# A layer of two attentions and two expert blocks on 8 cores: the order of steps in the second attention, and a router that waits for its banks one by one

## The chip, the cores and the metric

One Trainium2 chip, all 8 cores, one launch. Each core runs the same program on its own tokens and talks to no other core. The metric is the time of the slowest core in microseconds (us).

## What is computed

```python
x = L0_attn_a_x                                    # (2, 2048, 256), float32
x = x + attn_a(layernorm(x), ...)                  # 16 heads of 16, groups of 32 tokens, half of the heads shifted by 16
x = x + ffn(layernorm(x), ...)                     # router and 8 experts, every token through all of them
x = x + attn_b(layernorm(x), ...)                  # 16 query heads, 4 key heads, rope, window 64 and 16 meta tokens
x = x + ffn(layernorm(x), ...)                     # the same router and experts again

def attn_b(x, Wq, bq, Wkv, bkv, Wo, bo):
    q, k, v = ...                                  # projections; rope on q and k
    # for each chunk: softmax(q k^T / 4 + mask) v, over the meta tokens and the window
    return y @ Wo + bo

def ffn(x, Wg, Wu, Wd, Ga, Gb, Ua, Ub, Da, Db, Wr, temperature):
    weights = _router_weights(x, Wr, temperature)  # (b, t, 8)
    gate = x @ Wg[e] (+ x @ Ga[e] @ Gb[e] for e < 2)
    up = x @ Wu[e] (+ x @ Ua[e] @ Ub[e] for e < 2)
    out = (silu(gate) * up) @ Wd[e] (+ the same through Da, Db for e < 2)
    return sum over e of weights[:, e] * out[e]
```

## The kernel before

Each core holds 5 tiles of 128 tokens: tile 0 is the halo of tokens that lie ahead of its own 512, tiles 1 to 4 are its own. Four stages follow each other: attention A ("aa"), experts 1 ("f1"), attention B ("ab" is its projection, "at" the attention itself), experts 2 ("f2"). Each engine has its own instruction list, in the order in which the stage functions write it, and semaphores tie them together. So an engine's order is fixed by hand, and an instruction that waits holds back all that stands behind it on its engine.

**Experts.** A stage runs over two blocks of tiles, and each block over 16 steps (expert by half of its hidden width). Step n has a gate product and an up product on TensorE (`pair`, 12 matmuls), SiLU on ScalarE, a product on VectorE (L1093), a rounded copy `mid_hi` on ScalarE (L1019), the remainder `mid_lo` on VectorE (L1108), and two steps later the down product on TensorE (`down`) and the weighted addition to x on VectorE (`add_unit`, L1077). The router of block 1 (`router_b`) is worked out during block 0. In f1 the low-rank products of the first two experts are also made during block 0, in the two banks `misc_ps`: six products, alternating between the banks, each added to its weights on VectorE by `dve_merge` (L444) at steps 2, 3, 5, 6, 8 and 9. The router of block 1 then needs the same banks for its transposes (L241), bank 0 at step 9 and bank 1 at step 10.

**Attention B.** Projections of tiles 0 to 2 are made during f1, those of tiles 3 and 4 (`late_a`, `late_b`) at the start of the stage. The attention runs over 8 units u = 2 i + j (own tile i, half of the heads j). Unit u goes: q parts (ScalarE `split_hi`, GpSimd `split_lo` L1481), TensorE `transpose_q`, ScalarE copy of qT and of the key window (L1512, with L1517 for the meta keys of the first units), TensorE `scores` (mask L1747, then L1754), VectorE `find_max` L1661 and `subtract` L1671, ScalarE `exps` L1609, VectorE `sum_up` (L1682, and the reciprocal L1687), GpSimd `normalize` L1568, TensorE `transpose_p`, ScalarE `save_pT` L1603, TensorE `weigh_values` L1790. After both units of a tile: VectorE `save_yT` L1695, TensorE `output` (L1803 for the bias, L1805), VectorE `residual` L1701. Step u of TensorE's loop issues scores(u+2), weigh_values(u-1), transpose_q(u+3) and transpose_p(u+1); step u of VectorE's loop find_max, subtract(u+2) and sum_up(u+1). `s_ps` has one buffer: scores(u) wait for the subtraction of unit u-1.

After the loop come the last tiles' outputs and the router of f2's first block (`router`, tiles 1 and 2): VectorE statistics L198, GpSimd `pool_scale` L210 and L212, VectorE `dve_normalize` L219, TensorE transposes L241, ScalarE `act_hi` L248, VectorE `dve_lo` L253, TensorE `pe_logits` L263, then `first_pair` (the gate and up product of f2's step 0) and `pe_logits_back` L277.

Of the kernel before, what the change touches and what calls it, by code (L numbers as in the profile page):

```python
# [855 lines left out]
def experts(nc, keep, t, spans, banks, blocks, routers, before, out=None, attn_b=None, io=None, pieces=None, tail=None, clear=()):  # L856
# [191 lines left out]
    def vector(dve):  # L1048
# [36 lines left out]
        for b in range(len(blocks)):  # L1085
            cols = columns(b)
            late = (5 if pieces else 2) if b == 0 else 0
            for s in range(S):
# [16 lines left out]
                elif s == 1:  # L1105
# [38 lines left out]
    def tensor(pe):  # L1144
# [19 lines left out]
        for b in range(len(blocks)):  # L1164
            late = (5 if pieces else 2) if b == 0 else 0
            for s in range(S):
                n = b * S + s
                if n:
                    pair(pe, n)
                if n == 2 and blocks[0][1]:  # L1170

                    pe.wait_ge(pad_set, 2 * MIDS)
# [6 lines left out]
                if b < LAST:  # L1179
# [242 lines left out]
def attend_b(nc, keep, t, spans, proj, router, before, first_pair):  # L1422
# [19 lines left out]
    r_sum = t.sb("r_sum", [P, N])  # L1442
# [94 lines left out]

    def sync(sp):
# [24 lines left out]
    def gpsimd(pool):  # L1563
        def normalize(u):
            s = u % RING

            pool.wait_ge(r_ready, u + 1)
            pool.tensor_tensor(probs[s][:], probs[s][:], r_sum[:].unsqueeze(2).to_broadcast([P, N, KEYS]),  # L1568
                               ALU.mult).then_inc(p_ready, 1)

        def step(i, j):
# [15 lines left out]
        router.pool_scale()  # L1587

    def scalar(act):
# [21 lines left out]
        def step(i, j):  # L1611
# [8 lines left out]
            if u >= 1 and u + 2 == NU - 1:  # L1620

                exps(u + 2)
            save_pT(u, j)
# [6 lines left out]
            if has(u, 4):  # L1630
                window(act, i + 2, j, u + 4)

# [3 lines left out]
        save_qT(1, 1)  # L1636
        meta_and_window(act, 1)
# [4 lines left out]
        split_hi(act, 1, 1, 3)  # L1642
# [6 lines left out]
        act.activation(keep["warmed"][:], keep["idle"][:, 0:1], ACT.Silu)  # L1649
        router.act_hi(0)  # L1650
        router.act_logits()

    def vector(dve):
# [21 lines left out]
        def sum_up(u):  # L1675
# [13 lines left out]
        def save_yT(i):  # L1689

            dve.wait_ge(o_ready, i * U + U)
            if i >= 1:

                dve.wait_ge(wo_ready, i)
            dve.tensor_copy(yT[:].rearrange("p r c t -> p c r t"),  # L1695
                            yT_ps[:, 0:YW].rearrange("p (c r t) -> p c r t", r=RH, t=CHUNK)).then_inc(yT_saved, 1)

        def residual(i):

            dve.wait_ge(wo_ready, i + 1)  # L1700
            dve.tensor_tensor(x_sb[:, FIRST_OWN + i, :], x_sb[:, FIRST_OWN + i, :], wo_ps[:, 0:D], ALU.add).then_inc(x_added, 1)  # L1701

        def step(i, j):
# [3 lines left out]
            if j == 1 and i >= 2:  # L1707
                residual(i - 2)
# [5 lines left out]
            if has(u, 1):  # L1714
                sum_up(u + 1)

# [3 lines left out]
        subtract(0)  # L1720
        proj.dve_cos(late_a)
        sum_up(0)
        find_max(1)
        subtract(1)
# [3 lines left out]

        dve.wait_ge(x_added, router.n)
        router.dve_statistics()  # L1730
        router.dve_normalize()
        residual(OWN_TILES - 2)
        save_yT(OWN_TILES - 1)
        router.dve_lo(0)
        residual(OWN_TILES - 1)

    def tensor(pe):
# [57 lines left out]
        def output(i, half):  # L1795
            if half == 0:
                if i == 0:

                    pe.wait_ge(proj.qkv_saved, TILES)
                else:  # L1800

                    pe.wait_ge(x_added, i)
                pe.matmul(wo_ps[:, 0:D], proj.ones[:], proj.bo[:], start=True, stop=False)  # L1803
                pe.wait_ge(yT_saved, i + 1)
            ins = pe.matmul(wo_ps[:, 0:D], yT[:, half].rearrange("p c t -> p (c t)"), proj.wo[:, half, :],  # L1805
                            start=False, stop=(half == 1))
            if half:
                ins.then_inc(wo_ready, 1)

# [240 lines left out]
```

## Time and profile before

| | us |
|---|---|
| median of the 2 runs | 301.29 (298.56 and 304.03) |
| the profiled execution | 297.77 |
| its span on the slowest core (core 1) | 295.9 |
| spans of the 8 cores | 291.1 to 295.9 |
| TensorE busy on that core | 264.2 (89%) |
| VectorE, ScalarE, GpSimd busy | 177.4, 119.6, 88.6 |
| mean granted TensorE clock, core by core | 0.939 to 0.951 |

The spans leave out some 1.9 us ahead of the first and behind the last instruction (297.77 less 295.9). f1 runs on core 1 from about 62 to 164 us, attention B from 164 to 216, f2 to the end. A granted clock of 1.00 is TensorE's upper level (2.4 GHz), 0.50 the lower one (1.2 GHz).

### The profile page before, as it was taken

What the parts mean: (1) busy time and instruction counts of PE and PEld (TensorE: products, weight loads), DVE (VectorE), ACT (ScalarE), POOL (GpSimd) and SP (SyncE); (2) the same over time, 40 slices, a digit from 0 to 9 for tenths busy, and PEclk for the clock granted to TensorE, in tenths of its full rate; (3) what the DMA queues carried; (4) which work ended last, traced back from release to release, by engine and by line L of the source; (5) the groups of instructions that cost most, each with busy time, mean ns of one, the idle gap of its engine ahead of it and who ended that gap; (6) DMA issues with size and microseconds to landing.
All of it is one profiled execution on the core that took longest, in us unless ns stands there. A gap on an engine that the chain in (4) does not pass through costs nothing.

```text
span 295.9 us, 7305 instructions; the slowest of 8 cores (291.1 to 295.9 us)
## 1 busy us (share of the span) xinstructions
PE 264.2 (89%) x2847; PEld 229.2 (77%) x2847; DVE 177.4 (60%) x456; ACT 119.6 (40%) x310; POOL 88.6 (30%) x169
## 2 busy tenths in 40 slices
PE   8689895789999799999999777988898999999992
PEld 3356664669899799999999545876688999999991
DVE  3515537626876364785557689578357755765552
ACT  2537522224433142323435736675442334333330
POOL 0476826106223110510225265364332105000000
PEclk9799977759999799999999897799999999999999
DMA  6995510005000000000002102000000000000001
GB/s 182 299 314 164 168 56 2 4 2 171 0 2 1 0 2 0 2 0 3 0 3 44 27 0 55 0 3 3 2 0 2 0 2 0 19 21 1 2 0 35
DMA packets 8017, 11.80 MB, mean 40 GB/s; under 512 B 1165, under 2 KB 3886, under 8 KB 7984
## 3 DMA queue, kind: packets, MB, share of 16 engines
q1 hardware_dynamic: 7260, 11.22, 12.6%
q8 instruction: 22, 0.36, 0.5%
q10 hardware_dynamic: 724, 0.13, 0.3%
q14 instruction: 11, 0.09, 0.1%
HBM read 9.90 MB, written 0.52 MB: 35 GB/s over the span
## 4 chain that ended last, share of the span: by engine, by line
PE 71%; DVE 14%; issue 5%; ACT 3%; POOL 3%; DMA 2%; DVEq 0%; POOLq 0%; ACTq 0%
PE f_out_ps L914 15%; PE f_gate_ps L914 15%; PE f_up_ps L914 15%; PE aa_qkv_ps L769 5%; PE f_misc_ps L1332 2%; PE at_yT_ps L1790 2%; PE aa_s_ps L784 2%; PE at_pT_ps L1767 2%; DMA keep_x<-in_x 2%; PE aa_att_ps L797 1%; ACT at_probsT L1603 1%; DVE f_up_ps L1093 1%; DVE keep_x L1077 1%; PE aa_att_ps L806 1%; DVE at_neg_max L1661 1%
## 5 line engine op out<-in xcount | busy, mean ns | idle before, releaser
L1019 ACT CAST f_mid_hi<-f_up_ps 128x256 fp32r<-128x256 f32 (+1 forms) x64 | 25.2, 393 | 68.4 <-DVE f_up_ps L1093 68.4
L1093 DVE TENSOR_TENSOR f_up_ps<-f_up_ps,f_silu 128x256 f32<-128x256 f32 (+1 forms) x64 | 29.1, 454 | 31.9 <-PE f_up_ps L914 30.5
L914 PE MATMUL f_out_ps<-keep_w_hi,f_mid_hi 128*128 128x256 f32 x144 | 41.5, 288 | 2.5 <-DVE f_mid_lo L1108 2.0
L1108 DVE TENSOR_TENSOR f_mid_lo<-f_up_ps,f_mid_hi 128x256 fp32r<-128x256 f32 (+1 forms) x64 | 28.6, 447 | 24.5 <-ACT f_mid_hi L1019 24.4
L1014 ACT ACTIVATE f_silu<-f_gate_ps 128x256 f32<-128x256 f32 (+1 forms) x64 | 25.9, 404 | 40.3 <-PE f_gate_ps L914 40.0
L421 POOL TENSOR_TENSOR keep_w_lo<-aa_stage,keep_w_hi 128x512 fp32r<-128x512 f32 x24 | 30.1, 1276 | 38.3 <-ACT keep_w_hi L416 38.3
L914 PE MATMUL f_out_ps<-keep_w_lo,f_mid_hi 128*128 128x256 f32 x144 | 40.8, 283 | 0.0
L914 PE MATMUL f_out_ps<-keep_w_hi,f_mid_lo 128*128 128x256 f32 x144 | 40.3, 280 | 0.0
L1077 DVE SCALAR_TENSOR_TENSOR keep_x<-f_out_ps,keep_w_fin,keep_x 128x256 f32<-128x256 f32 x72 | 33.5, 475 | 2.5 <-issue 1.8
L914 PEld LDWEIGHTS f_out_ps<-keep_w_hi,f_mid_hi 128*128 128x128 f32 x144 | 27.2, 189 | 4.2 <-DVE f_mid_lo L1108 3.9
L914 PEld LDWEIGHTS f_out_ps<-keep_w_lo,f_mid_hi 128*128 128x128 f32 x144 | 27.2, 189 | 0.0
L914 PEld LDWEIGHTS f_out_ps<-keep_w_hi,f_mid_lo 128*128 128x128 f32 x144 | 27.2, 189 | 0.0
L914 PE MATMUL f_gate_ps<-keep_xT_hi,keep_w_hi 128*128 128x352 f32 (+1 forms) x64 | 20.9, 327 | 0.0
L914 PE MATMUL f_up_ps<-keep_xT_hi,keep_w_lo 128*128 128x352 f32 (+1 forms) x64 | 20.1, 314 | 0.0
L914 PE MATMUL f_up_ps<-keep_xT_hi,keep_w_hi 128*128 128x352 f32 (+1 forms) x64 | 20.1, 313 | 0.0
L914 PE MATMUL f_up_ps<-keep_xT_lo,keep_w_hi 128*128 128x352 f32 (+1 forms) x64 | 20.0, 313 | 0.0
L914 PE MATMUL f_gate_ps<-keep_xT_hi,keep_w_lo 128*128 128x352 f32 (+1 forms) x64 | 19.9, 312 | 0.0
L914 PE MATMUL f_gate_ps<-keep_xT_lo,keep_w_hi 128*128 128x352 f32 (+1 forms) x64 | 19.9, 312 | 0.0
L914 PE MATMUL f_gate_ps<-f_xT_hi,keep_w_hi 128*128 128x256 f32 x64 | 19.3, 301 | 0.0
L914 PE MATMUL f_up_ps<-f_xT_hi,keep_w_lo 128*128 128x256 f32 x64 | 18.2, 284 | 0.0
L914 PE MATMUL f_up_ps<-f_xT_hi,keep_w_hi 128*128 128x256 f32 x64 | 18.1, 283 | 0.0
L914 PE MATMUL f_gate_ps<-f_xT_lo,keep_w_hi 128*128 128x256 f32 x64 | 18.1, 283 | 0.0
(216 smaller groups left out, 622.3 us busy)
## 6 DMA issues: line engine op xcount, KB each, us to landing
aa_stage<-in_pieces SPq DMA_DIRECT2D x8, 768.0 KB, 9.4
aa_wa<-in_wa SPq DMA_DIRECT2D x1, 768.0 KB, 7.9
out<-keep_x SPq DMA_DIRECT2D x4, 128.0 KB, 1.8
keep_x<-in_x SPq DMA_DIRECT2D x1, 384.0 KB, 5.2
aa_lowA<-in_lowA SPq DMA_DIRECT2D x1, 384.0 KB, 14.6
aa_lowB<-in_lowB SPq DMA_DIRECT2D x1, 384.0 KB, 14.9
ab_w<-in_wb SPq DMA_DIRECT2D x1, 384.0 KB, 3.5
at_vw<-ab_v SPq DMA_DIRECT2D x4, 96.0 KB, 2.6
```

Of the source, the lines that this page charges most:

```text
L421: pool.tensor_tensor(self.keep["w_lo"][:, p, :], self.place(p)[:, 0, :], self.keep["w_hi"][:, p, :].bitcast(F32), ALU.subtract).then_inc(s ...
L769: ins = pe.matmul(o, xT[:, c, a:a + P], wa[:, s, c, :], start=False, stop=(c == DC - 1))
L784: ins = pe.matmul(s_ps[s][g, c * w:(c + 1) * w], qT[g, c, :], kT[g, c].rearrange("p h j -> p (h j)"), start=False, stop=(c == PAIRS - 1))
L914: ins = pe.matmul(out_ap, a, b, start=(n == 1), stop=(n == 3 * len(pairs)))
L1014: act.activation(silu[k][:, cols], gate_ps[k][:, cols], ACT.Silu).then_inc(silu_done, 1)
L1019: act.copy(mid_hi[s % MIDS][:, cols], up_ps[k][:, cols]).then_inc(hi_done, 1)
L1077: ins = dve.scalar_tensor_tensor(xs, out_ps[half][:, k, :], w, xs, ALU.mult, ALU.add)
L1093: dve.tensor_tensor(up_ps[k][:, cols], up_ps[k][:, cols], silu[k][:, cols], ALU.mult).then_inc(mid_done, 1)
L1108: dve.tensor_tensor(mid_lo[s % MIDS][:, cols], up_ps[k][:, cols], mid_hi[s % MIDS][:, cols].bitcast(F32), ALU.subtract).then_inc(lo_done, 1)
L1332: ins = pe.matmul(self.qkv_ps[:, 0:QKV_B], self.xT[i % 2][:, c, :], self.w[:, c, :], start=(c == 0), stop=(c == DC - 1))
L1767: ins = pe.transpose(pT_ps[0:KEYS, n * P:(n + 1) * P], probs[s][:, n, :], ident[:])
L1790: ins = pe.matmul(yT_ps[q:q + VPAD, c * w:(c + 1) * w], vw[0:KEYS, i, c, j * M + m, :], probsT[j][0:KEYS, m * CHUNKS + c, half * w:(half + ...
```

## The change

In f1, TensorE's wait for all six merges ahead of the first router transposes becomes a wait for five there, and one for the sixth ahead of the second transposes.

In attention B:
- TensorE: scores(1) come before the projections of both late tiles, not between them. `output(i)` is issued whole in step (i+1, 1); before, its second half came a step later. At the end, weigh_values(6) and the router's transposes stand ahead of transpose_p(7); then come output(2), the logits, f2's first pair and the logits' way back, and only then weigh_values(7). output(3) is issued in f2, behind its second pair.
- VectorE: find_max(1) and subtract(1) come before the cosine products of `late_a`. `residual(i-1)` ends step (i, 1), a step pair earlier than before. The router's statistics end step 5, its normalization follows sum_up(7) in step 6, `dve_lo` is in step 7. save_yT(3) and residual(3) are issued in f2, behind `mid_lo` of its steps 0 and 1.
- `r_sum` gets a second buffer, so that a reciprocal waits for the normalization two units back.
- GpSimd: split_lo(3) comes first; pool_scale comes after normalize(6).
- ScalarE: split_hi(3) moves ahead of the meta keys of unit 1; the load of the SiLU table moves to step 5, act_hi ahead of the last save_pT.

```diff
@@ experts, tensor @@
+                if n == 1:
+                    before["pe_rest"](pe)
...
-                    if pieces and s == 4 + late:
-                        pe.wait_ge(pieces.low_added, MERGED)
+                    if pieces and s in (4 + late, 5 + late):
+                        pe.wait_ge(pieces.low_added, MERGED - 1 + s - (4 + late))
                     if s == 4 + late:
                         router_b.pe_transposes(0)
@@ experts, vector: behind mid_lo @@
+                if n < 2:
+                    before["dve_rest"][n](dve)
@@ attend_b, gpsimd @@
+            if u == NU - 3:
+                router.pool_scale()
+        split_lo(pool, 1, 1, 3)
         proj.pool_sin(late_a)
         normalize(0)
-        split_lo(pool, 1, 1, 3)
         proj.pool_sin(late_b)
         proj.pool_lo(late_a)
         run(step)
-        router.pool_scale()
@@ attend_b, scalar @@
+            if u == NU - 1:
+                router.act_hi(0)
             save_pT(u, j)
...
+            if u == NU - 3:
+                act.activation(keep["warmed"][:], keep["idle"][:, 0:1], ACT.Silu)
...
         save_qT(1, 1)
+        split_hi(act, 1, 1, 3)
         meta_and_window(act, 1)
...
         exps(0)
-        split_hi(act, 1, 1, 3)
         window(act, 1, 0, 2)
@@ attend_b, vector @@
-            if u >= 1:
-                dve.wait_ge(p_ready, u)
-            dve.reciprocal(r_sum[:], sums[:]).then_inc(r_ready, 1)
+            if u >= 2:
+                dve.wait_ge(p_ready, u - 1)
+            dve.reciprocal(r_sum[u % 2][:], sums[:]).then_inc(r_ready, 1)
...
             if j == 1 and i >= 1:
                 save_yT(i - 1)
-            if j == 1 and i >= 2:
-                residual(i - 2)
...
             if has(u, 1):
                 sum_up(u + 1)
+            if u == NU - 2:
+                router.dve_normalize()
+            if u == NU - 1:
+                router.dve_lo(0)
+            if j == 1 and i >= 1:
+                residual(i - 1)
+            if u == NU - 3:
+                dve.wait_ge(x_added, router.n)
+                router.dve_statistics()
...
         subtract(0)
+        find_max(1)
+        subtract(1)
         proj.dve_cos(late_a)
         sum_up(0)
-        find_max(1)
-        subtract(1)
@@ attend_b, tensor @@
+            if u >= 1:
+                weigh_values(u - 1)
+            if u == NU - 1:
+                pe.wait_ge(proj.kT_saved, TILES)
+                router.pe_transposes(0)
             if not has(u, 1):
                 transpose_p(u)
-            if u >= 1:
-                weigh_values(u - 1)
...
-            if j == 0 and i >= 2:
-                output(i - 2, 1)
             if j == 1 and i >= 1:
-                output(i - 1, 0)
+                output(i - 1)
...
+        scores(1, 1, True)
         proj.pe_project(late_a)
-        scores(1, 1, True)
         proj.pe_project(late_b)
         run(step)
-        weigh_values(NU - 1)
-        output(OWN_TILES - 2, 1)
-        pe.wait_ge(proj.kT_saved, TILES)
-        router.pe_transposes(0)
-        output(OWN_TILES - 1, 0)
-        output(OWN_TILES - 1, 1)
         router.pe_logits()
         first_pair(pe)
         router.pe_logits_back()
+        weigh_values(NU - 1)
...
+        pe_rest=lambda pe: output(OWN_TILES - 1), dve_rest=(lambda dve: save_yT(OWN_TILES - 1), last_residual))
```

## Rows read from the trace of the kernel before

**Rows 1.** The page, core 1: engine, busy us (share of the span), instructions.
```profile
PE 264.2 (89%) x2847; PEld 229.2 (77%) x2847; DVE 177.4 (60%) x456; ACT 119.6 (40%) x310; POOL 88.6 (30%) x169
```

**Rows 2.** The waits, core 1: who waited for whom, total us, times, longest.
```profile
PEld f_misc_ps L241 <- DVE aa_stage L444: 2.2, 1, 2.2
```

**Rows 3.** The timeline of f1 near 97 us: start, us, engine, line, operation.
```profile
96.00 0.68 DVE L444 TENSOR_TENSOR aa_stage<-aa_stage,f_misc_ps 128x512 f32<-128x512 f32 x1
...
98.63 0.67 DVE L444 TENSOR_TENSOR aa_stage<-aa_stage,f_misc_ps 128x512 f32<-128x512 f32 x1
99.36 0.20 PEld L241 LDWEIGHTS f_misc_ps<-keep_ident,f_xn 128*128 128x128 f32 x2 [2.22 <-DVE aa_stage L444]
```

**Rows 4.** Two-microsecond windows behind it: busy us (count) by engine, granted clock, DMA.
```profile
98.00:100.00 2.00, 0.64 (x5) 0.64 (x6) 1.31 (x3) 0.29 (x1) 1.27 (x1) 0.98 0.00 0
100.00:102.00 2.00, 2.00 (x8) 2.00 (x8) 0.00 (x0) 0.46 (x1) 0.00 (x0) 0.50 0.00 0
102.00:104.00 2.00, 2.00 (x12) 2.00 (x12) 0.53 (x1) 0.20 (x1) 0.00 (x0) 0.67 0.00 0
```

**Rows 5.** The timeline of attention B, 164 to 190 us.
```profile
164.41 0.11 PEld L1747 LDWEIGHTS at_s_ps<-ab_mask,keep_ident_bf 128*128 128x128 bf16 x2 [0.41 <-ACT at_keys L1517]
...
170.10 0.39 ACT L1491 CAST at_q_parts<-ab_q 128x256 fp32r<-128x256 f32 x1
...
171.54 0.56 DVE L1342 TENSOR_TENSOR ab_qkv<-f_misc_ps,ab_bias 128x384 f32<-128x384 f32 x1 [2.87 <-PE f_misc_ps L1332]
...
172.54 1.08 DVE L1682 TENSOR_REDUCE at_sums<-at_probs 128x8 f32<-128x896 f32 x1
...
173.77 1.10 DVE L1661 TENSOR_REDUCE at_neg_max<-at_s_ps 128x4 f32<-128x448 f32 x2
173.94 1.68 POOL L1568 TENSOR_TENSOR at_probs<-at_probs,at_r_sum 128x896 f32<-128x896 f32 x1 [0.30 <-DVE at_r_sum L1687]
...
175.58 0.87 POOL L1481 TENSOR_TENSOR at_q_parts<-ab_q,at_q_parts 128x128 fp32r<-128x128 f32 x2
...
176.48 1.17 POOL L1357 TENSOR_TENSOR ab_by_sin<-ab_qkv,ab_rope 128x320 f32<-128x320 f32 x1
176.85 1.09 DVE L1369 TENSOR_TENSOR ab_q<-ab_by_cos,ab_by_sin 128x256 f32<-128x256 f32 x1
...
181.29 1.01 ACT L1603 COPY at_probsT<-at_pT_ps 112x1024 f32<-112x1024 f32 x1
...
182.34 1.92 PE L1790 MATMUL at_yT_ps<-at_probsT,at_vw 112*32 112x64 f32 x32 [1.13 <-ACT at_probsT L1603]
...
189.06 1.16 DVE L1661 TENSOR_REDUCE at_neg_max<-at_s_ps 128x4 f32<-128x448 f32 x2 [3.58 <-PE at_s_ps L1754]
```

**Rows 6.** A window of the same stage, columns as in rows 4.
```profile
182.00:184.00 2.00, 1.66 (x32) 1.66 (x32) 2.00 (x5) 0.98 (x5) 1.74 (x2) 0.50 0.37 95
```

**Rows 7.** The timeline at step 4: the second half of an output.
```profile
198.79 0.30 PEld L1805 LDWEIGHTS at_wo_ps<-ab_wo,at_yT 128*128 128x128 f32 x2
```

**Rows 8.** The timeline of the end of attention B and the start of f2.
```profile
205.35 1.08 DVE L1682 TENSOR_REDUCE at_sums<-at_probs 128x8 f32<-128x896 f32 x1
...
208.56 0.75 DVE L198 BATCH_NORM_STATS2 keep_r_stats<-keep_x 128x6 f32<-128x256 f32 x2
...
210.79 0.74 DVE L219 TENSOR_SCALAR f_xn<-keep_x,keep_r_mv,keep_r_rstd 128x256 f32<-128x256 f32 x2 [1.08 <-POOL keep_r_rstd L212]
...
211.86 1.28 ACT L1649 ACT_TABLE_LOAD   x1
...
216.42 0.19 PEld L914 LDWEIGHTS f_gate_ps<-keep_xT_hi,keep_w_hi 128*128 128x128 f32 x1
...
218.59 0.19 PEld L914 LDWEIGHTS f_gate_ps<-keep_xT_hi,keep_w_hi 128*128 128x128 f32 x1
...
224.14 0.22 POOL L353 TENSOR_TENSOR keep_r_mask<-keep_r_first,keep_r_none 128x16 f32<-128x16 f32 x1
...
227.54 0.39 PE L914 MATMUL f_out_ps<-keep_w_hi,f_mid_hi 128*128 128x256 f32 x1 [1.20 <-DVE f_mid_lo L1108]
```

More of the change, by code:

```diff
@@ L1441, in attend_b @@
     sums = t.sb("sums", [P, N])
-    r_sum = t.sb("r_sum", [P, N])
+    r_sum = [t.sb(f"r_sum{s}", [P, N]) for s in range(2)]
     yT = t.sb("yT", [P, RH, CHUNKS, CHUNK])
@@ L1536, in head_pe, with save_yT, residual, output @@
         transpose_q(pe, s)
+    def save_yT(i):
+        dve = nc.vector
+        dve.wait_ge(o_ready, i * U + U)
+        if i >= 1:
+            dve.wait_ge(wo_ready, i)
+        dve.tensor_copy(yT[:].rearrange("p r c t -> p c r t"),
+                        yT_ps[:, 0:YW].rearrange("p (c r t) -> p c r t", r=RH, t=CHUNK)).then_inc(yT_saved, 1)
+    def residual(i):
+        dve = nc.vector
+        dve.wait_ge(wo_ready, i + 1)
+        dve.tensor_tensor(x_sb[:, FIRST_OWN + i, :], x_sb[:, FIRST_OWN + i, :], wo_ps[:, 0:D], ALU.add).then_inc(x_added, 1)
+    def output(i):
+        pe = nc.tensor
+        if i == 0:
+            pe.wait_ge(proj.qkv_saved, TILES)
+        else:
+            pe.wait_ge(x_added, i)
+        pe.matmul(wo_ps[:, 0:D], proj.ones[:], proj.bo[:], start=True, stop=False)
+        pe.wait_ge(yT_saved, i + 1)
+        for half in range(2):
+            ins = pe.matmul(wo_ps[:, 0:D], yT[:, half].rearrange("p c t -> p (c t)"), proj.wo[:, half, :],
+                            start=False, stop=(half == 1))
+        ins.then_inc(wo_ready, 1)
+    def last_residual(dve):
+        residual(OWN_TILES - 1)
+        dve.wait_ge(x_added, OWN_TILES)
     def sync(sp):
@@ L1567, in normalize @@
             pool.wait_ge(r_ready, u + 1)
-            pool.tensor_tensor(probs[s][:], probs[s][:], r_sum[:].unsqueeze(2).to_broadcast([P, N, KEYS]),
+            pool.tensor_tensor(probs[s][:], probs[s][:], r_sum[u % 2][:].unsqueeze(2).to_broadcast([P, N, KEYS]),
                                ALU.mult).then_inc(p_ready, 1)
@@ L1648, in scalar @@
         run(step)
-        act.activation(keep["warmed"][:], keep["idle"][:, 0:1], ACT.Silu)
-        router.act_hi(0)
         router.act_logits()
@@ L1683, in sum_up @@
             dve.wait_ge(sum_ready, u + 1)
-            if u >= 1:
-                dve.wait_ge(p_ready, u)
-            dve.reciprocal(r_sum[:], sums[:]).then_inc(r_ready, 1)
[L1689 to L1701, printed above, removed]
+            if u >= 2:
+                dve.wait_ge(p_ready, u - 1)
+            dve.reciprocal(r_sum[u % 2][:], sums[:]).then_inc(r_ready, 1)
         def step(i, j):
@@ L1727, in vector @@
         run(step)
[L1729 to L1735, printed above, removed]
     def tensor(pe):
@@ L1793, in weigh_values @@
             ins.then_inc(o_ready, 1)
[L1795 to L1808, printed above, removed]
         def step(i, j):
@@ L1903, in build @@
     f1_before = dict(x_added=a_done["x_added"], second_pair=lambda pe: pe.wait_ge(a_done["shift_ready"], TILES),
-                     first_down=lambda pe: None)
+                     first_down=lambda pe: None, pe_rest=lambda pe: None, dve_rest=(lambda dve: None,) * 2)
     b_head = Head(lambda s: later["head"].pe(s), lambda: later["head"].act(), lambda u: later["head"].pool(u))
@@ L1921, in free_outputs @@
         pe.wait_ge(b_done["yT_saved"], OWN_TILES)
-    f2_before = dict(second_pair=lambda pe: pe.wait_ge(b_done["pT_saved"], 2 * OWN_TILES), first_down=free_outputs)
+    f2_before = dict(second_pair=lambda pe: pe.wait_ge(b_done["pT_saved"], 2 * OWN_TILES), first_down=free_outputs, pe_rest=b_done["pe_rest"], dve_rest=b_done["dve_rest"])
     brief = Span(proj.brief, over_a.at)
```

2 lines of the change are left out of this document (1 added, 1 removed).

## The prediction

> **What bounds the kernel now.** I read the page first, then the waits, then the timeline and the windows of the two places that the diff touches. TensorE is busy 89% of the span and no other engine over 60% [rows 1], so an edit pays where TensorE stands idle, or runs at its lower level, with the path to the end going through it. The diff touches three such places on core 1.
>
> First, in f1 TensorE's weight loads stand still for 2.2 us until the last merge is done [rows 2]. The fifth merge (bank 0) ends at 96.68, the sixth (bank 1) at 99.30, and the first transposes follow at 99.36, although they write bank 0 [rows 3]. Behind this hole the granted clock is at 1.2 GHz for some three us [rows 4].
>
> Second, attention B's start. From 171.5 to 185 us VectorE is the busy one; then it idles 3.58 us for scores(4), because TensorE works through weigh_values(0), two sets of transposes and transpose_p(1) at the lower level [rows 5, 6]. So there the path goes save_pT(0) (ends 182.30), weigh_values(0), scores(4) (just ahead of 189.06), and VectorE's own length matters less than when save_pT(0) comes.
>
> Third, the end of attention B. From sum_up(7) at 205.35 to f2's first weight load at 216.42 everything is a chain across engines, and in f2 TensorE stands once more, 1.2 us until 227.54, for a `mid_lo` that is late because VectorE waited for the router's mask (ready at 224.36) [rows 8].
>
> **The change, part by part.** Minus is faster; all against the profiled execution (297.77 us, span 295.9).
>
> *Bank by bank (f1).* With the fifth merge done at 96.68, bank 0 is free before TensorE asks for it at 97.14 (99.36 less 2.22), so the whole 2.22 us go [rows 3]. The second wait stands a step later: between lie the transposes, one pair and one down product, some 3.4 us of work, so TensorE asks at about 100.6, when the sixth merge (99.30) is long in. The lower level goes with the hole: clock shortfall times width over rows 4 is 0.02 x 2 + 0.50 x 2 + 0.33 x 2 = 1.7 us of TensorE work lost, and TensorE is busy 2.00 of 2.00 there [rows 4]. TensorE is the path from there on, so both arrive at the end: -3.9. Least: the hole alone, -2.2, if another place brings the lower level on. I take -3.9.
>
> *Start of attention B.* ScalarE's split_hi(3) costs 0.39 [rows 5] and now stands ahead of the meta keys for which the first scores wait (0.41 at 164.41) [rows 5]: +0.4 for all that follows. GpSimd's split_lo(3) (0.87, now at 175.58) moves into GpSimd's idle time near 167 [rows 5]. scores(1) now run right behind the late tiles' transposes, about 169.2 to 171.0 at the lower level, the projection of late_a behind them to about 172.9 instead of 171.5. VectorE's idle 2.87 us ahead of the biased projection [rows 5] partly fills with find_max(1) and subtract(1) (1.10 and about as much, so 2.25): they run 171.1 to 173.35. Then come the cosine products (about 1.1, from the gap between 171.54 and 172.54), and sum_up(0) starts at about 174.5 instead of 172.54 [rows 5]. normalize(0) follows 1.40 behind sum_up's start (173.94 less 172.54): 175.9 to 177.6, before 173.94 to 175.62. Next on GpSimd is the sine product of late_b (1.17, with its copies 1.7) without split_lo in front: it starts near 177.65 instead of 176.48, and the key remainders of late_a end near 180.0 instead of 179.1. Everything up to save_pT(0) hangs in ScalarE's queue behind the key transposes made from these: save_pT(0) starts near 182.2 instead of 181.29 [rows 5]. That early unit 1 is worth nothing here: its exps are ready three us sooner, and no engine on the path asks for them. Sum: +0.9 at weigh_values(0). Some of it comes back, since TensorE's lower level does not move with it and scores(4) then end at the upper one: I take +0.7. Bounds: -0.5 (VectorE's order saves that much in find_max(2), which would be right if save_pT(0) held its place) and +1.5.
>
> *The steps.* The half output of step 4 (two weight loads, 0.3) lay between weigh_values(3) and scores(7) where TensorE didn't pause [rows 7]: -0.3. Its other places, the residuals' new places and the second `r_sum` lie in idle time of their engines: 0.
>
> *The end.* With scores(7) at 201.45 (0.3 earlier), VectorE goes: find_max, subtract(7) to 203.7, sum_up(6) to 204.95, residual(1) 0.45, statistics and aggregates 1.2, so 206.6; sum_up(7), 1.08 and the reciprocal [rows 8], to 207.95, which is 0.65 later than now (207.31); normalization of x 0.74 [rows 8] to 208.75; save_yT(2) to 209.15. The rstd is ready before (206.6 and 1.1 of GpSimd). TensorE: transpose_p(6) to 207.85, then weigh_values(6), which by the bank of yT waits for save_yT(2): 209.2 to 210.3. Router transposes to 210.9, transpose_p(7) (normalize(7) ends 209.8) to 211.8, output(2) 0.75, logits 0.45: first pair at 212.95 instead of 216.42 [rows 8], -3.5. The SiLU table's 1.28 us [rows 8] fall between save_pT(5) and save_pT(6), where ScalarE idles 2.7. Work is given back: weigh_values(7) (1.05) ahead of the second pair, which starts at 215.95 instead of 218.59; output(3) (0.75) behind it: the third pair at -1.9. VectorE's added save_yT(3) (0.4) and residual(3) (0.45) sit ahead of the router's exponentials, which come 2.05 earlier all the same. The mask, known 3.5 earlier, is no longer waited for, which gives 0.5 more: the weights start 2.55 before the present 224.40, and with them the `mid_lo` for which TensorE stands until 227.54 [rows 8]. That stall is set by VectorE in both kernels, so the end's worth is -2.55 with the steps' -0.3 in it, or -2.25 by itself. Bounds: -1.3 and -2.6.
>
> Here a rule bears against the change. dve_normalize (0.74 for two, in one-input form) will run beside GpSimd's normalize(7); in the present trace it never runs beside GpSimd. A VectorE product of two inputs from SBUF, begun beside a running GpSimd product, took 1.09 and ended at 177.94, just behind that product's 177.65 [rows 5]; the sum over probabilities at 205.35, one input, kept its 1.08 beside normalize(6) [rows 8]. The Trainium skill, "SBUF — State Buffer", section "Who interferes with whom", says that tensor_scalar too can enter a two-port mode and then block against GpSimd for a whole instruction. With two inputs the trace agrees; of a tensor_scalar beside GpSimd it shows nothing. What that would do stands below as a rival.
>
> Sum: -3.9 + 0.7 - 0.3 - 2.25 = -5.75, so 297.77 - 5.75 = 292.0, which is 0.981 of the time. The two runs shown spread from 298.56 to 304.03. On their median the same ratio gives 295.6, on the lower one 292.8. I name 295.0, since the next runs may fall as these did.
>
> **The rivals.**
> 1. *The lower level comes at the end as well.* TensorE now has a new hole from 207.85 to 209.2, 1.35 us with sparse work around it. Holes of 1.1 to 2.2 us went ahead of the lower level in f1 and at 182 [rows 4, 6]; others of 1.2 near 205 and 209 did not. One stretch as in rows 4 costs 1.7: sum -4.0, 293.7 profiled, 297 on the median.
> 2. *dve_normalize waits for normalize(7)*, until 209.8: save_yT(2) and weigh_values(6) come 1.05 later, sum -4.7, 293.1 profiled.
> 3. *Attention's start gains instead of losing.* If weigh_values(0) to scores(4) ran at the upper level (now 6.7 us from 182.34 to 189.0, 1.92 of them weigh_values(0) [rows 5]; a third of it, some 2.2, would go), the sum is -7.9 at most; 289.9 to 291 profiled. For it: unit 1's earlier scores fill TensorE's hole at 174 to 175.5. Against it: the hole at 181 to 183, ahead of the fall, grows.
> 4. *The wait only moves.* The weights of the last two experts hang on the sixth merge by way of ScalarE and GpSimd (a rounding of 0.6 and a product of 1.3). By my count they are ready about 0.9 before the pair that needs them comes. If TensorE waited there for its 2.2, and the clock fell too, f1 gives nothing: sum -1.9, 295.9 profiled.
> 5. *Slower than before: the lower level stays on through attention B.* The place is 182 to 216, where TensorE's matmuls are small and the hole ahead grows by 0.9. Each us at 1.2 GHz loses half a us where TensorE is the path. It decides from 11.5 us of additional lower level (half of it eats 5.75); over the 26 us from 190 to 216 it costs up to 13, sum +7, 305 profiled. Against it: in the present trace the clock comes back with this same work.
>
> **How the numbers follow.** About 2% (6 us) is what a measurement of this kernel tells from no change. Chances: forecast 0.48 (-4.8 to -6.6), rival 1 0.15, rival 2 0.08, rival 3 0.16, rival 4 0.07, rival 5 0.03, the rest 0.03 for two of them together. Over 2% faster hold rival 3 and the half of the forecast's band beyond -6, with the ends of the bounds: 0.39. Slower by over 2%: 0.03. The remainder, 0.58, is within. For the range: the ratios of rivals 3 and 1 on bases from 298.56 to 301.29 reach from 290 to 298; what the base itself may do widens it to 289.8 to 299.2.
>
> **What would show it.** In f1: no wait of L241 for L444, and clock 1.00 through the window at 100 us. In attention B: sum_up(0) about 2 us later against the first scores, save_pT(0) about 0.9 later by the stage's clock, VectorE still idle some 3.5 ahead of find_max(4). At the end: f2's first pair about 3.5 earlier than now relative to scores(7) plus 0.3, weigh_values(7) behind it, the third pair 1.9 earlier, TensorE's stall of 1.2 at f2's third down product still there. Wrong would make me: a fresh lower-level stretch behind 209, attention's start shortened, or a stall in f1 at the seventh expert's pair.

## The result, and the profile after

The changed kernel takes 293.79 us (median of 11 runs), the kernel before, measured beside it, 304.36 (10 runs). On both sides some runs fell in a slower state, in which the cores of one die are granted a lower clock, so the ratio is formed from the other runs alone. It is 0.9835, 95% interval [0.9778, 0.9892]: 1.65% faster, clear of no difference. The profiled execution took 293.09 us (before 297.77), its slowest core (core 6) 291.3 (before 295.9).

The page of the changed kernel, core 6, answers to [rows 1]: a core 4.6 us shorter with the same counts of instructions; TensorE's busy time fell by 1.8 us and VectorE's grew by 1.8, of which 1.44 are the router's normalization at the end (below).

```profile
PE 262.4 (90%) x2847; PEld 228.3 (78%) x2847; DVE 179.2 (62%) x456; ACT 119.9 (41%) x310; POOL 88.7 (30%) x169
```

**Where the time went.** The cores' spans differ by several us by what happens before f1, so I cut each core's trace at the same instructions and took the medians over the 8 cores (us, one execution each). The cuts are f1's first SiLU; f1's first router transposes (the weight load of [rows 2]); attention B's first scores (their mask's weight load); weigh_values(0); scores(7); the router's logits; the end.

| kernel | SiLU to transposes | to first scores | to weigh_values(0) | to scores(7) | to logits | to end | SiLU to end |
|---|---|---|---|---|---|---|---|
| before | 35.05 | 65.1 | 17.85 | 18.25 | 15.4 | 79.9 | 231.5 |
| changed | 32.6 | 63.85 | 19.1 | 15.8 | 14.7 | 80.8 | 227.45 |

By stages: the banks -3.7 in the first two columns, attention B's start and steps -1.2, its end -0.7, f2 +0.9. Medians of stages do not add up: these make -4.7, while the last column says -4.05. The means over the 8 cores add up: -3.55, -0.8, -0.8 and +1.0, together -4.1. Entries carry an error of up to 0.1, since some starts were read to a tenth.

*f1.* The timeline of the changed kernel, core 6, answers to [rows 3]. The first transposes now stand 0.41 us behind the fifth merge's end (96.04 + 0.68), with no bracket of idle time behind them, and the sixth merge starts 1.5 us after them.

```profile
96.04 0.68 DVE L444 TENSOR_TENSOR aa_stage<-aa_stage,f_misc_ps 128x512 f32<-128x512 f32 x1
...
97.13 0.24 PEld L241 LDWEIGHTS f_misc_ps<-keep_ident,f_xn 128*128 128x128 f32 x2
...
98.67 0.68 DVE L444 TENSOR_TENSOR aa_stage<-aa_stage,f_misc_ps 128x512 f32<-128x512 f32 x1
```

Its windows, columns as in [rows 4]: the granted clock stays at 1.00 where it read 0.50 and 0.67.

```profile
98.00:100.00 2.00, 2.00 (x16) 2.00 (x15) 1.71 (x4) 0.79 (x2) 1.30 (x1) 1.00 0.00 0
100.00:102.00 2.00, 2.00 (x18) 2.00 (x17) 1.48 (x5) 1.25 (x3) 0.47 (x1) 1.00 0.00 0
102.00:104.00 2.00, 2.00 (x16) 2.00 (x16) 0.86 (x2) 0.69 (x2) 0.82 (x1) 1.00 0.04 8
```

*The start of attention B.* The timeline of core 6, against [rows 5]:

```profile
160.97 0.11 PEld L1775 LDWEIGHTS at_s_ps<-ab_mask,keep_ident_bf 128*128 128x128 bf16 x2 [0.74 <-ACT at_keys L1521]
...
170.83 1.08 DVE L1724 TENSOR_REDUCE at_sums<-at_probs 128x8 f32<-128x896 f32 x1
...
178.90 1.00 ACT L1643 COPY at_probsT<-at_pT_ps 112x1024 f32<-112x1024 f32 x1
...
179.96 1.09 PE L1818 MATMUL at_yT_ps<-at_probsT,at_vw 112*32 112x64 f32 x32 [1.13 <-ACT at_probsT L1643]
...
183.72 1.16 DVE L1703 TENSOR_REDUCE at_neg_max<-at_s_ps 128x4 f32<-128x448 f32 x2 [0.62 <-PE at_s_ps L1782]
```

Counted from the first scores (at 160.97, before at 164.41), sum_up(0) comes after 9.86 us (8.13 before), save_pT(0) after 17.93 (16.88), but find_max(4) after 22.75 (24.65), and VectorE's 3.58 us in front of it have shrunk to 0.62. weigh_values(0) takes 1.09 us, not 1.92: it runs at the upper level. The windows say why: the lower level now comes at 165 us, and has ended before weigh_values(0); before, it came twice, near 168 and again at 182 [rows 6]. Core 6 is one of five cores of this execution with that picture; on the other three (2, 3 and 5) a further stretch at the lower level began 1.0 to 1.1 us behind weigh_values(0), and they took 1.1 us longer from there to scores(7).

```profile
164.00:166.00 2.00, 1.49 (x8) 0.55 (x8) 1.17 (x3) 1.18 (x3) 0.00 (x0) 0.70 0.00 0
166.00:168.00 2.00, 2.00 (x10) 1.59 (x11) 1.03 (x2) 1.57 (x6) 0.00 (x0) 0.50 0.00 0
...
172.00:174.00 2.00, 2.00 (x5) 0.58 (x3) 0.68 (x2) 0.00 (x0) 1.68 (x1) 0.50 0.00 0
174.00:176.00 2.00, 2.00 (x17) 1.80 (x17) 1.97 (x5) 0.27 (x2) 1.67 (x3) 0.74 0.00 0
176.00:178.00 2.00, 1.57 (x10) 0.80 (x8) 2.00 (x5) 1.96 (x9) 0.61 (x3) 1.00 0.22 49
...
182.00:184.00 2.00, 1.86 (x23) 1.34 (x23) 1.34 (x3) 1.72 (x4) 0.82 (x1) 1.00 0.01 3
```

*The end.* The timeline of core 6, against [rows 8]:

```profile
200.46 1.68 POOL L1607 TENSOR_TENSOR at_probs<-at_probs,at_r_sum 128x896 f32<-128x896 f32 x1 [2.21 <-DVE at_r_sum L1729]
...
200.71 0.75 DVE L198 BATCH_NORM_STATS2 keep_r_stats<-keep_x 128x6 f32<-128x256 f32 x2
...
201.34 1.28 ACT L1675 ACT_TABLE_LOAD   x1
...
203.11 2.18 DVE L219 TENSOR_SCALAR f_xn<-keep_x,keep_r_mv,keep_r_rstd 128x256 f32<-128x256 f32 x2
203.14 1.68 POOL L1607 TENSOR_TENSOR at_probs<-at_probs,at_r_sum 128x896 f32<-128x896 f32 x1
203.51 1.01 ACT L1643 COPY at_probsT<-at_pT_ps 112x1024 f32<-112x1024 f32 x1 [0.68 <-PE at_pT_ps L1795]
205.22 0.41 DVE L1549 COPY at_yT<-at_yT_ps 128x256 f32<-128x256 f32 x1
205.70 1.70 PEld L1818 LDWEIGHTS at_yT_ps<-at_probsT,at_vw 112*32 112x32 f32 x32 [2.47 <-issue]
205.73 1.92 PE L1818 MATMUL at_yT_ps<-at_probsT,at_vw 112*32 112x64 f32 x32 [2.25 <-DVE at_yT L1549]
...
211.05 0.19 PEld L914 LDWEIGHTS f_gate_ps<-keep_xT_hi,keep_w_hi 128*128 128x128 f32 x1
...
222.87 0.39 PE L914 MATMUL f_out_ps<-keep_w_hi,f_mid_hi 128*128 128x256 f32 x1 [0.26 <-DVE f_mid_lo L1108]
```

The router's normalization (two instructions) took 0.74 before and takes 2.18 here, beside GpSimd's normalize(7). save_yT(2) stands behind it, weigh_values(6) behind that, and TensorE stands idle for 2.47 us (the hole). It then works at the lower level, as the windows of core 6 show:

```profile
204.00:205.00 1.00, 0.00 (x0) 0.00 (x0) 1.00 (x2) 0.52 (x1) 0.82 (x1) 1.00 0.00 0
205.00:206.00 1.00, 0.27 (x7) 0.30 (x9) 0.63 (x2) 0.00 (x0) 0.00 (x0) 0.89 0.00 0
206.00:207.00 1.00, 1.00 (x24) 1.00 (x22) 0.00 (x0) 0.00 (x0) 0.00 (x0) 0.50 0.00 0
...
208.00:209.00 1.00, 1.00 (x7) 1.00 (x6) 0.00 (x0) 0.27 (x1) 0.00 (x0) 0.50 0.00 0
209.00:210.00 1.00, 1.00 (x9) 1.00 (x8) 0.65 (x1) 0.41 (x2) 0.00 (x0) 0.91 0.00 0
```

Core 1 of the same execution has the same hole (2.46) but no lower level behind it; scores(7) to the logits took 13.1 us there, against 14.7. So the clock costs 1.6 at the end, and the difference of two cores is a first measure of it. Core 0 had a stretch of twice the length there and took 15.9.

### The profile page after: what moved, and what is told of

It is laid out like the page before. It is cut to its first block, busy times and chain, and to the rows that moved or that the text cites. A ratio compares the mean times of both kernels' runs of the same rounds, so it can differ in the third digit from the quotient of the medians.

```text
span 291.3 us, 7305 instructions; the slowest of 8 cores (285.7 to 291.3 us)
## 1 busy us (share of the span) xinstructions
PE 262.4 (90%) x2847; PEld 228.3 (78%) x2847; DVE 179.2 (62%) x456; ACT 119.9 (41%) x310; POOL 88.7 (30%) x169
## 3 DMA queue, kind: packets, MB, share of 16 engines
q1 hardware_dynamic: 7260, 11.22, 12.8%
## 4 chain that ended last, share of the span: by engine, by line
PE 72%; DVE 13%; issue 5%; POOL 3%; ACT 3%; DMA 1%; DVEq 0%; ACTq 0%; POOLq 0%
PE f_gate_ps L914 16%; PE f_out_ps L914 16%; PE f_up_ps L914 15%; PE aa_qkv_ps L769 5%; PE f_misc_ps L1336 3%; PE aa_s_ps L784 2%; POOL at_probs L1607 2%; PE aa_att_ps L797 2%; DMA keep_x<-in_x 1%; PE at_yT_ps L1818 1%; DVE at_sums L1724 1%; DVE f_up_ps L1093 1%; PE aa_att_ps L806 1%; PE f_misc_ps L434 1%; PE aa_qkv_ps L767 1%
## 5 line engine op out<-in xcount | busy, mean ns | idle before, releaser
L914 PE MATMUL f_up_ps<-f_xT_hi,keep_w_hi 128*128 128x256 f32 x64 | 18.1, 283 | 0.0
L914 PE MATMUL f_gate_ps<-f_xT_lo,keep_w_hi 128*128 128x256 f32 x64 | 18.1, 283 | 0.0
## 6 DMA issues: line engine op xcount, KB each, us to landing
aa_lowB<-in_lowB SPq DMA_DIRECT2D x1, 384.0 KB, 15.8
```

Of the source, the lines that this page charges most:

```text
L914: ins = pe.matmul(out_ap, a, b, start=(n == 1), stop=(n == 3 * len(pairs)))
```

## The experiments

All ratios are to the kernel before, run on the same chip. The table gives the same cuts as above (medians of 8 cores); the last column counts the cores with a stretch at the lower level between scores(7) and the logits.

| kernel | SiLU to transposes | to first scores | to weigh_values(0) | to scores(7) | to logits | to end | SiLU to end | cores |
|---|---|---|---|---|---|---|---|---|
| changed, first run | 32.6 | 63.85 | 19.1 | 15.8 | 14.7 | 80.8 | 227.45 | 7 |
| changed, again | 32.4 | 63.8 | 19.15 | 16.85 | 14.7 | 80.8 | 227.1 | 6 |
| banks only | 32.4 | 63.6 | 17.85 | 18.15 | 15.4 | 79.9 | 227.1 | 0 |
| attention only | 35.2 | 65.3 | 19.2 | 15.8 | 14.5 | 80.8 | 230.85 | 6 |
| save first | 32.7 | 63.9 | 19.1 | 15.8 | 12.05 | 80.8 | 224.45 | 0 |
| hole filled | 32.8 | 63.8 | 19.05 | 15.8 | 13.1 | 80.8 | 225.4 | 0 |
| normalization ahead | 32.5 | 63.9 | 19.1 | 16.35 | 12.8 | 80.8 | 225.55 | 0 |
| start as before | 32.55 | 63.5 | 17.9 | 17.9 | 13.15 | 80.8 | 225.95 | 2 |
| start filled | 32.75 | 63.8 | 17.3 | 17.0 | 14.7 | 80.8 | 226.3 | 8 |
| save first, start as before | 32.5 | 63.55 | 17.9 | 18.0 | 12.0 | 80.8 | 224.8 | 0 |
| save first, start filled | 32.65 | 63.85 | 17.25 | 17.15 | 12.1 | 80.8 | 224.25 | 0 |

**1. Banks only**: the kernel before with the one edit of f1.

```diff
-                    if pieces and s == 4 + late:
-                        pe.wait_ge(pieces.low_added, MERGED)
+                    if pieces and s in (4 + late, 5 + late):
+                        pe.wait_ge(pieces.low_added, MERGED - 1 + s - (4 + late))
```

> The kernel before with the two bank waits of f1 alone. Theory of the prediction: 2.2 us of wait and 1.7 us of lost clock go, and both arrive at the end: the span behind f1's start is 3.9 us shorter (3.5 to 4.1), attention B and f2 unchanged. Rival (the later stages give it back, since they meet the clock in another phase): f1 is 3.9 shorter but attention B gets 1 to 3 us longer, so the whole gains 1 to 3.

Measured: 292.82 against 297.5 us, ratio 0.9844 [0.9790, 0.9898]. From the first SiLU to the end -4.4, somewhat beyond the 3.5 to 4.1 expected; up to attention B's first scores -4.15 (by the means of the cores -3.95, the other 0.4 coming in attention B, where two cores spent half as long at the lower level ahead of scores(7)). The waits of this kernel have no row of L241 for L444 any more, and its windows at 98 to 104 us have the clock at 1.00:

```profile
100.00:102.00 2.00, 2.00 (x18) 2.00 (x17) 1.48 (x4) 1.25 (x3) 0.30 (x1) 1.00 0.00 0
```

The one edit of f1 gives, within the intervals, what the whole change gives.

**2. Attention only**: the changed kernel with the single wait of before in f1 (the diff above, reversed).

> The changed kernel with before's single wait in f1, so the edits of attention B alone. If the parts add, the ratio to before is 0.995 to 1.000 (what the measured 0.9835 leaves beside the 3.9 us of f1, some 1.3%), and from the last scores to the router's logits it takes 14.5 to 15 us against 15.4. Rival (the two parts work through one another by the clock): faster by over 1% or slower than before.

Measured: 297.16 us, ratio 1.0013 [0.9984, 1.0042]. The wait is back, word for word as in [rows 2]:

```profile
PEld f_misc_ps L241 <- DVE aa_stage L444: 2.2, 1, 2.2
```

The ratio lies just above the 0.995 to 1.000 expected, and the end takes 14.5 as expected. All that the change does in attention B and f2 comes to nothing that can be measured in the whole time. By stages it is -1.1 from the first scores to scores(7), -0.9 from there to the logits, +0.9 in f2 (where weigh_values(7) and output(3) are done now) and +0.35 ahead of the first scores; from the first SiLU to the end -0.65 in this one execution. That would be a ratio of 0.998, just below the interval, so the ten runs don't confirm it.

**3. Save first**: the changed kernel with save_yT(2) issued ahead of the router's normalization.

```diff
-            if j == 1 and i >= 1:
+            if j == 1 and 1 <= i < OWN_TILES - 1:
                 save_yT(i - 1)
...
             if u == NU - 2:
+                save_yT(OWN_TILES - 2)
                 router.dve_normalize()
```

> The changed kernel with the copy of yT for tile 2 ahead of the router's normalization on VectorE, so weigh_values(6) no longer waits for the blocked normalization. Theory (the end lost its gain to that block, and to the clock that fell through the hole it makes): the hole ahead of weigh_values(6) shrinks by some 1.2 us to about 1.1, the lower level behind it goes on most cores, and last scores to logits drops from 14.7 to 11.9 to 13.5 us. Rival (the path goes through the router's normalization itself, not through weigh_values(6)): under 0.5 us.

Measured: 291.94 us, ratio 0.9819 [0.9784, 0.9855]; scores(7) to the logits 12.05 us. The timeline of its core 2:

```profile
204.86 0.38 DVE L1549 COPY at_yT<-at_yT_ps 128x256 f32<-128x256 f32 x1
205.02 1.68 POOL L1607 TENSOR_TENSOR at_probs<-at_probs,at_r_sum 128x896 f32<-128x896 f32 x1
205.16 2.02 DVE L219 TENSOR_SCALAR f_xn<-keep_x,keep_r_mv,keep_r_rstd 128x256 f32<-128x256 f32 x2
205.39 1.01 ACT L1643 COPY at_probsT<-at_pT_ps 112x1024 f32<-112x1024 f32 x1 [0.68 <-PE at_pT_ps L1796]
206.52 0.95 PEld L1819 LDWEIGHTS at_yT_ps<-at_probsT,at_vw 112*32 112x32 f32 x32 [1.41 <-issue]
```

The normalization is blocked as before (2.02) and now costs nothing, since weigh_values(6) doesn't stand behind it. What weigh_values(6) waits for now is its operand, which save_pT(6) has written by 206.40. The lower level is gone on all eight cores, although a hole of 1.41 us remains.

**4. Hole filled**: the changed kernel with nine matmuls whose result nobody reads, put into TensorE's hole ahead of weigh_values(6). The block stays.

```diff
+            if u == NU - 1:
+                pe.wait_ge(shift_ready, NU * M)
+                spin(pe, keep, s_ps[:, 0, :], 9)
             if u >= 1:
                 weigh_values(u - 1)
```

> The changed kernel with nine idle matmuls (zeros, 512 columns, into the free scores bank; they take no part in the result) in the hole ahead of weigh_values(6). The wait stays, only TensorE's idleness goes. Theory (the fallen clock costs 1.6 us there): the granted clock stays 1.00 near 202 to 209 on all cores and last scores to logits drops from 14.7 to 13.1 us. Rival (the lower level comes from the sparse work ahead of the hole, or costs nothing on the path): 14.4 or more.

Measured: 291.98 us, ratio 0.9822 [0.9787, 0.9857]; scores(7) to the logits 13.1 on all eight cores, no lower level there. The timeline of its core 7 has the block and no hole to speak of:

```profile
203.21 2.19 DVE L219 TENSOR_SCALAR f_xn<-keep_x,keep_r_mv,keep_r_rstd 128x256 f32<-128x256 f32 x2
203.24 1.68 POOL L1607 TENSOR_TENSOR at_probs<-at_probs,at_r_sum 128x896 f32<-128x896 f32 x1
...
203.41 2.11 PE L123 MATMUL at_s_ps<-keep_idle 128*128 128x512 bf16 x9
...
205.83 1.09 PE L1818 MATMUL at_yT_ps<-at_probsT,at_vw 112*32 112x64 f32 x32 [0.31 <-issue]
```

Runs 3 and 4 split the end. 14.7 - 13.1 = 1.6 us is the clock; 13.1 - 12.05 = 1.05 is the block by itself. It is less than the 1.44 by which the normalization grew, because save_pT(6), which ends at 204.52 on core 6 of the changed kernel, would have kept weigh_values(6) back for the rest.

**5. Normalization ahead**: run 3, and the normalization also issued ahead of sum_up(7), when GpSimd doesn't work on normalize(7) yet. A single execution.

```diff
-            if has(u, 1):
-                sum_up(u + 1)
             if u == NU - 2:
+                save_yT(OWN_TILES - 2)
                 router.dve_normalize()
+            if has(u, 1):
+                sum_up(u + 1)
```

> As the run with the copy of yT first, and the router's normalization also ahead of sum_up(7), so that it doesn't run beside GpSimd's normalize(7). Theory (GpSimd's running product holds it up): its two instructions take 0.74 to 0.80 us together again, not 2.18; last scores to logits 12.3 to 13.0, since normalize(7) comes 0.8 later. Rival (the 2.18 have another cause, such as its inputs): they stay over 1.5.

Measured: 291.99 us (the save's own edit as in run 3). The timeline of its core 0 shows the same two instructions at 0.74 again, with GpSimd's product only behind them:

```profile
203.14 0.70 POOL L212 TENSOR_TENSOR keep_r_rstd<-keep_r_ve,keep_minus_half 128x2 f32<-128x2 f32 x1
...
203.88 0.74 DVE L219 TENSOR_SCALAR f_xn<-keep_x,keep_r_mv,keep_r_rstd 128x256 f32<-128x256 f32 x2 [0.18 <-POOL keep_r_rstd L212]
...
204.53 1.08 DVE L1724 TENSOR_REDUCE at_sums<-at_probs 128x8 f32<-128x896 f32 x1
...
205.92 1.68 POOL L1607 TENSOR_TENSOR at_probs<-at_probs,at_r_sum 128x896 f32<-128x896 f32 x1 [2.08 <-DVE at_r_sum L1729]
```

This is the test of the mechanism, and it excludes the rival: the inputs are the same, and only GpSimd's product is gone from beside them. Over all eight cores the longest single one of these instructions is 0.411 to 0.415 us here; it was 1.857 to 1.865 in the changed kernel's first execution, and 1.859 to 1.867 on every core of run 2 and of the repetition. As a version it is no better than run 3 (12.8 against 12.05): sum_up(7) and normalize(7), now late, hold transpose_p(7).

**6. Start as before**: the changed kernel with the order of before at attention B's start on all four engines (here VectorE's and TensorE's part; split_hi(3) and split_lo(3) go back likewise).

```diff
         subtract(0)
-        find_max(1)
-        subtract(1)
         proj.dve_cos(late_a)
         sum_up(0)
+        find_max(1)
+        subtract(1)
...
-        scores(1, 1, True)
         proj.pe_project(late_a)
+        scores(1, 1, True)
```

> The changed kernel with the start of attention B in the order of before (scores(1) between the projections, maximum and subtraction of unit 1 behind the sum of unit 0, split parts of unit 3 at their old places). The prediction put the new start at a loss of 0.7 us. The stages measured since say otherwise: first to last scores took 36.1 before and 34.9 to 36.1 after. Theory (the new start gains, because the lower clock ends ahead of weigh_values(0)): first to last scores 35.5 to 36.1 here, with the lower level back between weigh_values(0) and scores(4). Rival (the prediction's account): 34.2 or less.

Measured: 294.36 us, ratio 0.9892 [0.9819, 0.9966]. First scores to scores(7) takes 35.8 us (17.9 + 17.9) against 34.9 and 36.0 in the two executions of the changed kernel, with 0.3 less ahead of it. That is the number that the theory named, and the rival's 34.2 or less falls. But the gain of the new start, which the theory drew from it, does not stand: from f1's transposes to scores(7) the mean over the cores is 99.0 here against 99.0 and 99.3 in the changed kernel's two executions. So the moved start is worth nothing, within the spread. What it changes is where the lower level falls: here again twice (near 164 and 176 us), and on only two of eight cores a third time at the end, although the block is there (1.864). That makes it 1.5 shorter in the stages (225.95 against 227.45), of which the whole run shows nothing.

**7. Start filled**: the changed kernel with 4, 2 and 2 matmuls whose result nobody reads, ahead of the late tiles' transposes and projections.

```diff
+        spin(pe, keep, yT_ps[:], 4)
         proj.pe_transpose_x(late_a)
+        spin(pe, keep, yT_ps[:], 2)
         proj.pe_transpose_x(late_b)
         scores(1, 1, True)
         proj.pe_project(late_a)
+        spin(pe, keep, yT_ps[:], 2)
         proj.pe_project(late_b)
```

> The changed kernel with eight idle matmuls (4, 2 and 2; zeros into the bank of yT, no part of the result) in TensorE's holes at the start of attention B. Theory A (the ten us of lower level there lie on the path): the granted clock there is 1.00 for most of the ten us and first scores to weigh_values(0) drops from 19.1 to 17.5 or less. Theory B (VectorE and GpSimd set that stretch, not TensorE): 18.6 to 19.3 whatever the clock does.

Measured: 294.07 us, ratio 0.9863 [0.9822, 0.9904]. Theory A holds for its stretch: the one with 5.1 us lost, which began 3 to 4 us behind the first scores, is gone, and weigh_values(0) comes 1.8 earlier (17.3). But a stretch then stands at 171 to 183 (scores(7) 1.2 later by it), and one at the end on all eight cores. From first scores to scores(7) that makes 34.3, which is 0.6 below the changed kernel's first execution and 1.7 below its second. The whole time, 0.9863, is no better than the changed kernel's 0.9835 and 0.9872.

**8. Save first, start as before**, the edits of runs 3 and 6 together.

> The changed kernel with save_yT(2) ahead of the router's normalization (as in the save-first run) and the start of attention B in the order of before. Theory (the move of the start is worth nothing in itself, the save-first end does not need it): by the stages of the two single runs 32.6 + 63.5 + 35.8 + 12.05 + 80.8 = 224.75 us from f1's first SiLU to the end, 0.3 more than save-first alone, so the time is within 0.5 us of it (about 292). Rival (the order of the start decides where the lower clock level comes later): a stretch of lower level falls at the end of attention B, scores(7) to the router's logits takes 13.7 or more instead of 12.05, and the whole is 226.4 or more.

Measured: 291.74 against 298.2 us, ratio 0.9774 [0.9735, 0.9812]; stages 224.8 as expected, none of the eight cores with a lower level at the end. The rival, that the start's order brings it there, falls.

**9. Save first, start filled**, the edits of runs 3 and 7 together.

> The changed kernel with save_yT(2) ahead of the router's normalization and the eight idle matmuls at the start of attention B. Theory (the gains add): first scores to scores(7) 34.3 us as with the filled start, scores(7) to the logits 12.05 as with save-first, whole from f1's first SiLU 223.5, that is 1 us below save-first alone, about 291 us of time. Rival (lost clock is only moved: with the start filled a stretch of lower level comes at the end, as it did on seven of eight cores in the filled-start run): scores(7) to the logits 13.7, whole 225.1, that is 0.7 above save-first alone.

Measured: 291.49 us, ratio 0.9768 [0.9723, 0.9812], the lowest here, though not clear of run 8. No lower level at the end, against the rival; from the first SiLU to the end 224.25, only 0.2 below run 3 where 1 was expected: first scores to scores(7) takes 34.4 in the median as expected, but on three of eight cores weigh_values(0) to scores(7) took 18.0 to 18.1 in place of 17.0, with 3.4 us of clock lost, nearly all of it behind weigh_values(0).

**10. The changed kernel again**, beside runs 8 and 9.

> The changed kernel itself, unaltered, on the same chip as the two combinations. Both theories: the ratio to the kernel before is that of its first measurement, 0.978 to 0.989; scores(7) to the logits 14.7 us on most cores, 13.1 where no lower level comes there. The theory that the end as it stands costs 2.65 us (1.05 by the blocked normalization, 1.6 by the clock) expects save-first to lie 0.7 to 1 per cent below it in the span of the median core.

Measured: 294.08 us, ratio 0.9872 [0.9837, 0.9907]. Scores(7) to the logits is 14.7 on six cores and 13.1 on the two without the lower level, as in the first execution. The intervals of runs 8 and 9 lie below this one's: one copy moved ahead of the normalization, with the start as before or filled, is worth 1% on top of the change. Neither start gained in the whole time by itself (runs 6 and 7), which leaves the gain to the copy. The copy alone (run 3) has an interval that overlaps this one's, so its own 1% rests on the stages: 12.05 us on every core where the changed kernel takes 14.7 on most.

## Why the prediction came out as it did

Right: the direction, and that f1's wait is the bulk. Wrong: the term of the end, the account of attention B's start, and the chances. They put 0.58 on a difference within 2%, on the ground that about 2% is what a measurement of this kernel tells from no change. The measured 1.65% lies within 2%, but its own interval is only 0.6% to either side, so it stands clear of no difference. (Of the band from -4.8 to -6.6 a third lies beyond -6, not half, so by the prediction's own numbers the 0.39 on over 2% should have been nearer 0.32.)

*Bank by bank, -3.9.* Right, in hole and clock. In run 1 it is -2.65 up to the transposes and -1.5 behind them, -4.15 together, or -3.95 by the means of the cores; in the changed kernel -2.45 and -1.25, the latter with some 0.3 of attention's later start in it. The wait only moving to the seventh expert (rival 4) has no trace.

*Start of attention B, +0.7, and steps, -0.3.* The delays were seen rightly: against the first scores, sum_up(0) comes 1.73 later (about 2 forecast) and save_pT(0) 1.05 later (0.9 forecast), and the first scores themselves some 0.3 later in run 2 than before (0.4 forecast). What failed is the sentence that the lower level does not move with it. It moved ahead of weigh_values(0), so that on core 6 this and scores(4) ran at 1.00; find_max(4) came 1.9 earlier, and VectorE's idle 3.5 us, which I said would stay, shrank to 0.62. This is rival 3's mechanism, but on five of eight cores only, and on three in the repetition; on the others a further stretch at the lower level follows weigh_values(0). Against run 1, which has the same f1, the medians of the stages from the transposes to scores(7) say 98.75 - 99.6 = -0.85 in the first execution and +0.2 in the repetition, where +0.4 was forecast. The means over the cores say -0.1 and +0.2. So the two terms together come to about nothing.

*The end, -2.25.* This is the step that failed: it took the router's normalization at 0.74 and let save_yT(2) and weigh_values(6) follow at once, at the upper level. In the stages it reads 12.2 us from scores(7) to the logits, and 80.85 behind them. The second was right (80.8), by another route than I gave: I let TensorE's stall of 1.20 at f2's third down product stay, and it fell to 0.26, which pays for half of the 1.8 us of work given back there. The first is 14.7 in place of 12.2, so that the end gave -0.7 + 0.9 = +0.2. With the copy moved out of the way it takes 12.05 (run 3), so the chain was counted rightly but for two additions.

First, the normalization was blocked by normalize(7): 1.05, as rival 2 priced it, with a chance of 0.08. The agreement to the hundredth is luck. Rival 2 let the normalization end with GpSimd's product and everything behind it come that much later; in fact it grew by 1.44, and save_pT(6) would have kept weigh_values(6) back for 0.4 of that. Second, the lower level came behind the hole: 1.6 (run 4), as rival 1 priced it (1.7), with 0.15. But rival 1's own condition, a hole of 1.35, brought nothing: run 3 has one of 1.41 and no lower level behind it. It took the hole of 2.47 that the block made. I had given the two together next to nothing, though the first lengthens the hole from which the second comes.

The block was in reach before the result. A VectorE product begun beside a GpSimd product had taken 1.09 us and ended just behind it [rows 5]; the same product takes 0.41 at 180.13 in that trace, begun 0.24 ahead of GpSimd's. The Trainium skill, "SBUF — State Buffer", section "Who interferes with whom", says that tensor_scalar can enter a mode with two ports and then be blocked for a whole GpSimd instruction; the trace agrees (2.18 for 0.74, and 0.74 again in run 5). I gave it 0.08 because no row of this kernel showed a tensor_scalar beside GpSimd; a lack of rows is no evidence against, and the move put it exactly there.

*Together.* Forecast for the profiled execution was -5.75. Measured was -4.68 (297.77 to 293.09, with another core the slowest), and -4.1 by the means of the cores from f1's first SiLU on. By the terms: f1 -3.95 to -4.15, start and steps -0.1 to +0.2 (+0.4 forecast), the end +0.2 (-2.25 forecast). The end's error of 2.45 is hardly offset by the others. That the ratio of 0.981 came out near the measured 0.9835 is luck in part; the repetition gave 0.9872.

What singles out the cores that fall to the lower level at the end is not the hole: it is 2.46 to 2.48 us on every core, and yet 6 to 8 of 8 cores fall in the changed kernel's two executions and in runs 2 and 7, and 2 of 8 in run 6. The traces show that it goes with when the hole comes. Counted from the start of the core's first stretch at the lower level in attention B, the hole ends 41.39 to 42.69 us later on all 11 cores without the fall (in the changed kernel's two executions and runs 2 and 6). On the 21 others of these four executions it ends 40.22 to 41.38 or 42.73 to 43.50 us later. (Run 7, where all eight fall, has its first stretch elsewhere.) No run set that moment on purpose, so this is a pattern and not a tested cause. By this pattern the 2 of 8 in run 6 need be no merit of the old start. A shorter or filled hole brings no fall (five kernels, 40 cores).

## What to carry to other kernels

When an edit moves a VectorE tensor_scalar or a product of two inputs, with all operands in SBUF, next to a long GpSimd product, price it as blocked until that product ends, and don't queue the copy that TensorE waits for behind it. Sums and statistics were not blocked here. Rivals that feed each other (a block that lengthens a hole, a hole ahead of a clock drop) need a joint chance, not a product. Cutting each core's trace at the same instructions tells shares of half a microsecond where spans differ by five, if the means are taken and not the medians, which don't add up. And a wait for all where one bank would do can outweigh a whole reordering.

## What the runs showed of the hardware that was not expected

- The profile starts the blocked instruction first: 203.11 for VectorE's, 203.14 for GpSimd's, and VectorE lost by a whole GpSimd product (1.68 long; the first of the two normalizations took 1.860). In run 3 GpSimd's start is 0.14 ahead and the first took 1.696. In both it ends 0.15 behind GpSimd's product.
- Not every VectorE instruction with its input in SBUF is held up: beside GpSimd's product of 1.68 us the sum over probabilities kept its 1.08 [rows 8], and the statistics (L198) kept 0.75 at 200.71 in the changed kernel, where GpSimd's normalize(6) ran from 200.46 to 202.14.
- The lower clock level is moved more easily than removed. From first scores to scores(7) before loses 1.7 + 3.4 = 5.1 us of clock; the changed kernel 5.1 in one piece (6.8 on three cores), the filled start 1.7 to 3.4 in a later one; yet that stretch of work takes 34.3 to 36.1 us in all of them, and 34.3 only where the start was filled.
- A hole of 1.41 us went without the lower level in eight of eight cores of run 3, the same place with 2.47 with it in seven of eight.
